# Comparison operands in PSUM, seven segments, and other moves in a scatter kernel

**Profiler page.** One profiled execution on the slowest core, in us unless ns is written; L12 is line 12 of the kernel. 1 busy time (PEld: TensorE's weight loads), 2 busy tenths in 40 slices (PEclk: granted clock), 3 DMA queues, 4 the chain that ended last, 5 costly groups with the idle time before them and its releaser, 6 DMA issues.

```text
span 4154.2 us, 88652 instructions
## 1 busy us (share of the span) xinstructions
PE 2787.4 (67%) x20072; PEld 2057.3 (50%) x20072; DVE 2505.4 (60%) x10175; ACT 1752.4 (42%) x5717; POOL 3045.1 (73%) x3143
## 2 busy tenths in 40 slices
PE   6576728888888766666666662077888888764267
PEld 4355516655555444444444441066666665564256
DVE  7466728877777533333333331088888887786398
ACT  6343713477777544444444441033444447300003
POOL 5777777777777777777777777777777777777760
PEclk9777958899999755555555555577777889887689
DMA  7999884411111111111111111333333431364354
GB/s 296 341 382 381 329 296 119 120 26 26 26 26 26 27 26 26 27 26 26 26 27 26 26 27 26 75 111 113 113 112 114 116 97 27 106 188 125 103 171 128
DMA packets 501095, 457.55 MB, mean 110 GB/s; under 512 B 154282, under 2 KB 472532, under 8 KB 500692
## 3 DMA queue, kind: packets, MB, share of 16 engines
q1 hardware_dynamic: 227124, 250.46, 18.3%
q10 hardware_dynamic: 173824, 154.15, 11.9%
q0 software_dynamic: 100000, 51.40, 5.5%
HBM read 223.10 MB, written 231.02 MB: 109 GB/s over the span
## 4 chain that ended last, share of the span: by engine, by line
POOL 35%; PE 19%; issue 17%; DMA 11%; DVE 10%; ACT 5%; SPq 2%; POOLq 1%; DVEq 0%; ACTq 0%
POOL sorted_rows L481 35%; PE start_ps L541 7%; ACT start_sb L674 5%; DMA position<-ahead 5%; DMA sorted_rows<-edges,position 5%; DVE peak_ps L873 4%; PE misc_ps L574 4%; DVE raised L856 2%; PE place_ps L547 2%; PE place_ps L549 2%; PE same_ps L515 2%; SPq L360 1%; PE same_ps L518 1%; PE hot_t_ps L502 1%; DVE picked L801 1%
## 5 line engine op out<-in xcount | busy, mean ns | idle before, releaser
L481 POOL DMA_INDIRECT sorted_rows<-edges,position x3125 | 3036.2, 972 | 984.4 <-issue 971.0
L674 ACT ACTIVATE start_sb<-start_ps 98x128 bf16<-98x128 f32 x3125 | 865.8, 277 | 1272.8 <-PE place_ps L549 574.8
L801 DVE CUSTOM_DVE_ANT_0 picked<-place_ps,hot_owner 128x128 bf16<-128x128 f32 x3125 | 884.6, 290 | 726.5 <-PE place_ps L549 652.8
L541 PE MATMUL start_ps<-hot_owner,hot_block 128*98 128x128 bf16 x3125 | 890.9, 285 | 528.1 <-ACT start_sb L674 461.6
L547 PE MATMUL place_ps<-start_sb,lent 98*128 98x128 bf16 x3125 | 793.3, 254 | 555.5 <-DVE rank_f L801 551.0
L541 PEld LDWEIGHTS start_ps<-hot_owner,hot_block 128*98 128x98 bf16 x3125 | 433.5, 139 | 1129.3 <-ACT start_sb L674 1053.2
L574 PE MATMUL misc_ps<-win,ident_f 128*128 128x224 f32 x2688 | 680.8, 416 | 222.8 <-DMA win<-sorted_rows 120.7
L549 PE MATMUL place_ps<-hot_owner,lent 128*128 128x128 bf16 x3125 | 799.3, 256 | 0.0
L574 PEld LDWEIGHTS misc_ps<-win,ident_f 128*128 128x128 f32 x2688 | 601.4, 231 | 262.4 <-issue 123.2
L547 PEld LDWEIGHTS place_ps<-start_sb,lent 98*128 98x128 bf16 x3125 | 387.1, 124 | 609.2 <-DVE rank_f L801 593.3
L518 PE MATMUL same_ps<-lent 98*128 98x128 bf16 x3125 | 631.0, 258 | 0.0
(11 more groups left out here) (85 smaller groups left out, 1611.4 us busy)
## 6 DMA issues: line engine op xcount, KB each, us to landing
sorted_rows<-zeros SPq DMA_DIRECT2D x110, 1568.0 KB, 17.3
win<-sorted_rows ACTq DMA_DIRECT2D x56, 1456.0 KB
edges<-in_edge_attr SPq DMA_DIRECT2D x625, 80.0 KB
sorted_rows<-edges,position POOLq DMA_INDIRECT x3125
win<-sorted_rows ACTq DMA_DIRECT2D x28, 1232.0 KB
win<-sorted_rows ACTq DMA_DIRECT2D x14, 1568.0 KB
win<-sorted_rows ACTq DMA_DIRECT2D x14, 896.0 KB
win<-sorted_rows SPq DMA_DIRECT2D x14, 896.0 KB
```

Source lines behind the costliest of these rows:

```text
L481: nc.gpsimd.indirect_dma_start(out=rows[:, :], out_offset=bass.IndirectOffsetOnAxis(ap=position[:, t:t + 1], axis=0), in_=edges[:, k, j * ...
L541: nc.tensor.matmul(start_ps[0:BLOCKS, 0:P], hot_block[:, t, :], hot_owner[:, t, :], start=False, stop=False, skip_group_check=True).then_i ...
L674: nc.scalar.activation(start_sb[:, j, :], start_ps[0:BLOCKS, 0:P], ACT.Copy)\
L801: nc.vector.tensor_tensor_reduce(out=picked[:, j, :], in0=place_slot(j), in1=hot_owner[:, t, :], scale=1.0, scalar=0.0, op0=ALU.mult, op1= ...
```

**Starting point.**

| | before |
|---|---|
| median time | 4158.01 us |
| profiled execution: own time / span | 4156.02 us / 4154.2 us |
| GpSimd busy | 3045.1 us (73%), 3143 instructions |
| TensorE / VectorE / ScalarE busy | 67% / 60% / 42% |
| first scatter starts / last scatter ends | 41.42 us / 4030.24 us |
| comparison for `hot_owner` (640 elements per partition) / `hot_block` (490) | 487 ns / 410 ns, 625 of each |
| maximum step with the PSUM tile (448 elements) | 629 ns |
| `raise` of 7 ranks / of 8 ranks (last segment) | 1791 ns / 2024 ns |
| period of one step of the last segment | 6.83 us |

**Computes.**

```python
seg_sum = segment_sum(edge_attr, src)                  # 12500 x 32
seg_max = segment_max(edge_attr, src)
cnt = segment_sum(ones, src)
seg_mean = seg_sum / max(cnt, 1); seg_max = where(cnt > 0, seg_max, 0)
h = concat([seg_sum, seg_max, seg_mean, u[0]], axis=1)  # 12500 x 97
h = relu(h @ W1 + b1)                                   # 12500 x 128
out = x + h @ W2 + b2                                   # 12500 x 64
```

**Change tried.** The comparisons no longer take a bfloat16 row of counts in SBUF, but a row of even counts in PSUM (fp32), each broadcast to two columns; the second copy of each id has 1 subtracted instead. The masks of the folds lie in the PSUM columns of the running maximum, one mask and one `raise` for all ranks of a half instead of two of each, and the running maximum begins with a copy. There are seven segments, the last with 3 chunks and 7 ranks. b2 is added to x between the folds of the fourth and the fifth segment, and read from PSUM. The last segment's sums are added to `run_sum` on VectorE instead of TensorE. TensorE does five filler matmuls ahead of the last segment. The six loads of weights are issued by ScalarE's queue instead of SyncE's. Six more planes are filled.

```diff
-SEGMENTS = [(4, 8, 1), (13, 14, 1), (66, 39, 3), (27, 22, 2), (11, 13, 1), (4, 8, 1)]
+SEGMENTS = [(4, 8, 1), (13, 14, 1), (67, 39, 3), (26, 22, 2), (8, 11, 1), (4, 8, 1), (3, 7, 1)]
-FILL_CHUNKS = 17
+FILL_CHUNKS = 18
...
-        beyond = peak_ps[:, 2 * COLS:BANK_COLS]
+        evens = peak_ps[:, 2 * COLS:2 * COLS + P // 2]
...
-            sp.dma_start(w1_sb[:, :], w1[0:CAT, :]).then_inc(weights_loaded, 16)
             ...
+            act.dma_start(w1_sb[:, :], w1[0:CAT, :]).then_inc(weights_loaded, 16)
             ...
-            nc.scalar.activation(owner_2[:, :, :], owner.unsqueeze(2).to_broadcast([P, TILES, 2]), ACT.Copy)
+            nc.scalar.activation(owner_2[:, :, 0], owner, ACT.Copy).then_inc(owner_paired, 1)
+            nc.scalar.activation(owner_2[:, :, 1], owner, ACT.Copy, bias=-1.0).then_inc(owner_paired, 1)
...
+                def warm_up():
+                    pe.wait_ge(sum_folded, q * (PAIRS * 2) + (pair_base[LAST] * 2 + 2))
+                    pe.wait_ge(edges_sent[GROUPS - 1], q * (CHUNKS * 16 * GROUP) + CHUNKS * 16 * GROUP)
+                    for _ in range(5):
+                        nc.tensor.matmul(misc_ps[:, :], ident_f[:, :], zeros[:, 0:BANK_COLS], start=True, stop=True)
...
-                    nc.tensor.matmul(last_sums[h], ident_f[:, :],
-                                     run_sum[:, f * SLOTS:(f + 1) * SLOTS, :].rearrange("p b f -> p (b f)"),
-                                     start=True, stop=False)
...
-            nc.vector.tensor_copy(iota_b[:, :], iota_i[:, :]).then_inc(const_cast, 1)
+            nc.vector.tensor_scalar(evens, iota_i[:, 0:P // 2], 2.0, None, ALU.mult).then_inc(const_cast, 1)
...
                         hot[:, a:z, :].rearrange("p t (v w) -> p t v w", w=2),
                         ids[:, bass.ds(at * CHUNK + a, z - a), :].unsqueeze(2).to_broadcast([P, z - a, pairs, 2]),
-                        iota_b[:, 0:values].rearrange("p (v w) -> p v w", w=2).unsqueeze(1)
-                        .to_broadcast([P, z - a, pairs, 2]), ALU.is_equal)
+                        evens[:, 0:pairs].unsqueeze(1).unsqueeze(3).to_broadcast([P, z - a, pairs, 2]), ALU.is_equal)
...
-                    half = depth[s] // 2
-                    raise_part(s, h, col, r, 0, half, steps).then_inc(unit_step, 1)
-                    dve.wait_ge(unit_step, steps + 2)
-                    raise_part(s, h, col, r, half, depth[s], steps + 2).then_inc(win_raised, 1)
+                    mask = peak_ps[:, h * 128:h * 128 + depth[s] * SLOTS].rearrange("p (r b) -> p r b", b=SLOTS)
...
+                    if a == 0:
+                        nc.vector.tensor_copy(peak, raised[:, :, 0, :]).then_inc(unit_step, 1)
...
+                    nc.vector.tensor_tensor(sums, sums, last_sums[h].rearrange("p (b f) -> p b f", f=FEAT), ALU.add)\
+                        .then_inc(sums_added, 1)
...
-                run_folds(dve, q, fold)
+                run_folds(dve, q, fold, [FOLDED_EARLY])
                 dve.wait_ge(x_loaded, q * (16 * (len(X_SPANS) + 1)) + 16 * (len(X_SPANS) + 1))
-                dve.wait_ge(edges_sent[GROUPS - 1], q * (CHUNKS * 16 * GROUP) + CHUNKS * 16 * GROUP)
-                nc.vector.tensor_tensor(x_sb[:, :].rearrange("p (b n) -> p b n", n=NODE_OUT),
-                                        x_sb[:, :].rearrange("p (b n) -> p b n", n=NODE_OUT),
-                                        b2_sb[:, :].unsqueeze(1).to_broadcast([P, BLOCKS, NODE_OUT]), ALU.add)\
+                dve.wait_ge(sum_folded, q * (PAIRS * 2) + (pair_base[FOLDED_EARLY + 1] * 2 + 2))
+                nc.vector.tensor_copy(peak_ps[:, 0:NODE_OUT], b2_sb[:, :]).then_inc(bias_moved, 1)
+                dve.wait_ge(bias_moved, q * 2 + 1)
+                x_blocks = x_sb[:, :].rearrange("p (b n) -> p b n", n=NODE_OUT)
+                nc.vector.tensor_tensor(x_blocks, x_blocks,
+                                        peak_ps[:, 0:NODE_OUT].unsqueeze(1).to_broadcast([P, BLOCKS, NODE_OUT]), ALU.add)\
                     .then_inc(x_biased, 1)
                 dve.wait_ge(x_biased, q + 1)
+                dve.sem_inc(bias_moved, 1)
+                run_folds(dve, q, fold, range(FOLDED_EARLY + 1, LAST))
```

More of the change, by code:

```diff
@@ L56, in build @@
     LAG_STORE = 5
-    EARLY_END, MIDDLE_END, LATE_END = 4, 12, 18
+    EARLY_END, MIDDLE_END, LATE_END = 4, 12, 19
     EARLY, MIDDLE, REMAIN = [(z - a) * FILLS for a, z in ((1, EARLY_END), (EARLY_END, MIDDLE_END), (MIDDLE_END, LATE_END))]
@@ L88, in build @@
     last_steps = 1 + len(levels(depth[LAST]))
-    pair_steps = [6 + d for d in depth[:LAST]] + [2 * last_steps]
-    step_base = [sum(ROUNDS * parts[j] * pair_steps[j] for j in range(s)) for s in range(SEGS + 1)]
-    STEPS = step_base[SEGS]
+    pair_steps = [3 + d for d in depth[:LAST]] + [2 * last_steps]
+    step_base = [1 + sum(ROUNDS * parts[j] * pair_steps[j] for j in range(s)) for s in range(SEGS + 1)]
+    STEPS = step_base[SEGS] - 1
     HALF_LAST = depth[LAST] // 2
-    assert HALF_LAST * 2 == depth[LAST]
     src_view = src.rearrange("(p t) -> p t", p=P)
@@ L109, in build @@
         iota_i = sb("iota_i", [P, P], I32)
-        iota_b = sb("iota_b", [P, P], BF16)
         iota_f = sb("iota_f", [P, RANKS], FP32)
@@ L180, in build @@
         peak = peak_ps[:, 0:2 * COLS].rearrange("p (h n) -> p h n", h=2)
-        beyond = peak_ps[:, 2 * COLS:BANK_COLS]
-        assert -(-DEPTH // 2) * SLOTS <= BANK_COLS - 2 * COLS
+        evens = peak_ps[:, 2 * COLS:2 * COLS + P // 2]
+        assert 2 * COLS + P // 2 <= BANK_COLS and DEPTH * SLOTS <= 128
         last_masks = [peak_ps[:, h * 128:h * 128 + depth[LAST] * SLOTS] for h in range(2)]
@@ L226, in build @@
         passes_ready = sem("passes_ready")
+        bias_moved = sem("bias_moved")
         x_biased = sem("x_biased")
+        sums_added = sem("sums_added")
         sums_taken = sem("sums_taken")
@@ L340, in load_half, with run_folds @@
                 .then_inc(win_loaded[h], 16)
-        def run_folds(eng, q, fold, begin_fold=None):
-            for of in range(FOLDED_EARLY, LAST):
+        def run_folds(eng, q, fold, folds, begin_fold=None):
+            for of in folds:
                 if begin_fold is not None:
@@ L416, in load_last @@
                     sp.wait_ge(win_raised, p * 2 + (f % 2 + 1))
-                    if f < 2:
-                        sp.wait_ge(unit_summed, p * 2 + (f % 2 + 1))
+                    sp.wait_ge(unit_summed, p * 2 + (f % 2 + 1))
                     load_half(sp, LAST, f, 0, f % 2)
@@ L596, in _ @@
                 nc.tensor.transpose(most_ps, most_p[:, :], ident_f[:, :]).then_inc(most_turned, 1)
-                run_folds(pe, q, fold)
+                def warm_up():
[3 more added lines that the diff above has]
+                        nc.tensor.matmul(misc_ps[:, :], ident_f[:, :], zeros[:, 0:BANK_COLS], start=True, stop=True)
+                run_folds(pe, q, fold, range(FOLDED_EARLY, LAST))
+                warm_up()
                 pe.wait_ge(mlp_prep, q * 4 + 4)
@@ L605, in sum_last @@
                     if f >= 2:
-                        pe.wait_ge(sums_taken, q * HALVES + (f - 1))
-                        pe.wait_ge(means_taken, q * HALVES + (f - 1))
-                    nc.tensor.matmul(last_sums[h], ident_f[:, :],
-                                     run_sum[:, f * SLOTS:(f + 1) * SLOTS, :].rearrange("p b f -> p (b f)"),
-                                     start=True, stop=False)
+                        pe.wait_ge(sums_added, q * HALVES + (f - 1))
                     for r in range(HALF_LAST):
-                        last = nc.tensor.matmul(last_sums[h], ident_f[:, :], paired[:, h, r, :], start=False,
-                                                stop=(r == HALF_LAST - 1))
+                        last = nc.tensor.matmul(last_sums[h], ident_f[:, :], paired[:, h, r, :], start=(r == 0),
+                                                stop=(r == depth[LAST] - HALF_LAST - 1))
+                    for r in range(2 * HALF_LAST, depth[LAST]):
+                        last = nc.tensor.matmul(last_sums[h], ident_f[:, :], win[:, h, r, :], start=False, stop=True)
                     last.then_inc(unit_summed, 1)
@@ L657, in _ @@
             end = end_register(act, "act_end")
+            act.dma_start(w1_sb[:, :], w1[0:CAT, :]).then_inc(weights_loaded, 16)
+            act.dma_start(w1_u[:, :], w1[CAT, :].rearrange("(h o) -> h o", o=1)).then_inc(weights_loaded, 16)
+            act.dma_start(b1_sb[:, :], b1.rearrange("(h o) -> h o", o=1)).then_inc(weights_loaded, 16)
+            act.dma_start(u_sb[:, :], u[0:1, :].to_broadcast([HID, 1])).then_inc(weights_loaded, 16)
+            act.dma_start(w2_sb[:, :], w2[:, :]).then_inc(weights_loaded, 16)
+            act.dma_start(b2_sb[:, :], b2.rearrange("(o n) -> o n", o=1).to_broadcast([P, NODE_OUT]))\
+                .then_inc(weights_loaded, 16)
             act.wait_ge(split_done, 3)
```

(62 more changed lines are left out.)

**Predicted.** The prediction took GpSimd's back-to-back scatters to bound the kernel and summed 4158 - 26 (scatters) - 2.5 (fills) - 1.5 (b2) - 4 (last segment) = 4124 us. Range: 4104 to 4151 us, 8 times in 10.

**Effect.** Change in run time: -0.19%.

The changed kernel takes 4147.11 us (median of 20 runs, 4137.03 to 4159.24) against 4156.47 us for the kernel before (20 runs, 4153.23 to 4160.53). The ratio is 0.9981, with a 95% interval of 0.9972 to 0.9990: faster by 0.2%. The forecast was 4124 us, with a range from 4104 to 4151 us: the time lies inside the range, but the gain is 9 us where 34 us were forecast.

What follows compares the result with a forecast made beforehand.

Steps and rivals of the forecast that it cites:

- GpSimd bounds the kernel: Whole kernel: 3125 scatters run back to back, 41.4 to 4030.2 us; other engines' work counts only if it delays or outlasts them.
- Comparisons with one operand in PSUM shorten the scatters, 26 us: Scatter stage: undisturbed pitch of 1.263 us would save 42 us; small operations with two SBUF operands stay, so 26 us counted.
- The fills begin earlier, 2.5 us: Kernel start: six weight loads leave the queue ahead of the fills, which gate the first scatter; it comes about 2.5 us earlier.
- b2 off the end of the path, 1.5 us: Kernel end: the b2 addition of 6.68 us leaves the path, but it covered the last window's load; 1.5 us counted.
- The last segment, seven ranks for eight, 4 us: Last segment: one rank fewer saves some 0.3 us in each of 14 VectorE steps, 4 us.
- Starts about 84 us before the last scatter and needs some 78, so it fits: New fold of 8 ranks near the end: starts about 84 us before the last scatter, needs some 78, adds no time.
- The way to slower: VectorE: comparisons cost 2 to 3.5 us more per chunk, ranking loses its lead or last fold outlasts scatters; 4175 us, slower 0.06.

**Why the forecast had the direction and missed the size.**

**Main cause.** The change let GpSimd's scatters end 42.8 us earlier and gave 38.1 us of this back as a new wait. VectorE makes the comparisons by which the edges are ranked, and it folds each segment of edge chunks once that segment's rows have landed. This row of work had become the longer path: the last fold ended 46.6 us behind the last scatter. With the same work, but the third segment's fold begun three chunks later, so that VectorE stood still for 90 us instead of 185, the kernel took 4103.58 us instead of 4147.11. With one chunk moved out of the third segment (66 instead of 67) it took 4112.34 us, with the six segments of before 4113.09 us. So the new cut into seven segments cost 34 us as it was made, and with the one chunk moved back it costs nothing.

**GpSimd bounds the kernel.** Right for the kernel before, where the last long wait of VectorE is one for scattered rows, and no longer right for the one after. The scatters run back to back in both, but the last segment follows the last scatter by 8.5 us before and by 46.6 us after. It was close before, too: the last fold ahead of the last segment ended 1.7 us behind the last scatter.

**Comparisons with one operand in PSUM shorten the scatters, 26 us.** The mechanism was right, the size too small: the last scatter ended 42.8 us earlier. With the two-byte comparisons put back the last scatter started at 4023.3 instead of 3986.5 us, so 37 us belong to them. With the same fp32 counts moved to SBUF the mean scatter rose from 958 to 1004 ns and the time to 4259 us, although the comparisons themselves took nearly the same time (825 and 665 ns against 816 and 660). It is where the operand lies that counts, not how fast the comparison is. The forecast had kept 16 of 42 us back for the small operations with two SBUF operands, without a row for it. They are worth next to nothing: after the change the pitch was 1.26 us even in the busiest ranking, and the 3125 scatters together last only 0.3 us longer than 3125 times their median of 958 ns. The forecast also gave 4150 us as the time if the comparisons do not lengthen the scatters. The measured 4147 us lies near it, but by chance: they do lengthen them.

**The fills begin earlier, 2.5 us.** They did (2.32 instead of 4.74 us), but the first scatter started at 40.80 instead of 41.42 us, and in the six other kernels with the same start between 41.0 and 41.5 us. The term was too large because the place in the queue was not the limit: the same 15.0 MB had to move in the first 42 us, at a mean of 357 GB/s in both kernels, and a fill took 20.9 us from issue to landing instead of 17.3.

**b2 off the end of the path, 1.5 us.** The addition took 6.69 us at its new place, where VectorE had no time to spare. With the third segment's fold begun three chunks later, where the folds are in time, the last segment starts 7.0 us after the last scatter's start, against 9.4 before: 2.4 us, near the forecast. VectorE waits 7.4 us there for the first window of the last segment, so the addition had indeed covered that load.

**The last segment, seven ranks for eight, 4 us.** It was 8.5 us: 107.0 against 115.5 us. A step takes 6.43 instead of 6.83 us, which is 5 us in 13 steps, near the forecast but for other reasons. With the six segments of before and eight ranks in the last one, a step took 7.13 us. So the missing rank saves 0.70 us a step, and the other edits there, the sums added by VectorE among them, cost 0.30. The other 3 us are one step of the kernel before that took 9.61 us; the longest one after took 7.23. What shortened it was not tried, the five filler matmuls included.

**"Starts about 84 us before the last scatter and needs some 78, so it fits".** This is the step that failed. The fold of 8 ranks took 84.1 us (3949.99 to 4034.09) and could start only 37.5 us before the last scatter ended. The forecast took the start from when the rows would be there and not from when VectorE would be free. Its time for the rows was right: with the third segment's fold begun three chunks later, VectorE stood waiting for them, the fold started 87.2 us before the last scatter ended, and it fitted.

To see when VectorE is free, its work had to be added up from the stretch in which it last stood still. The trace of before shows that place: a wait of 153 us between 2480 and 2760 us, and after it no long one until 3820 us.

- The gate, the moment at which the third segment's fold can begin, did not move with the scatters. This fold stands at chunk 95 and needs all rows of the third segment. With 67 chunks instead of 66 the wait was 184.9 instead of 153.2 us and ended at 2695.3 us, as before the change (2694.7), although the last scatter ended 43 us earlier. Put back, that one chunk brought the last segment forward by 28 us, and the median time by 35.
- The ranking from there took 917.9 us instead of 894.1. With the two-byte comparisons it took 861.0 us. So the slower comparisons (816 and 660 ns instead of 487 and 410, which is 2.9 us per chunk) cost 57 us of it, and the other edits saved 33. The forecast had this price of 2 to 3.5 us per chunk, but only for its way to slower and not for the start of the new fold.
- Behind the ranking come 421 us of work: 220.8 us for the fold of 22 ranks (231.3 before), 116.0 for the b2 addition and the fold of 11 ranks, 84.1 for the new fold. From the end of the ranking at 3613.2 us this gives 4034.1 us. Only the 92 us wait between the folds had been there to take the new work, and the scatters' own gain took 43 us of that away.

**The way to slower.** The forecast named the last fold outlasting the scatters, at 4175 us, and left it out of the sum. It happened, but cost 38 us against a gain that the forecast had also underrated, so that the kernel was still faster by 0.2%. That the time fell inside the stated range is luck. Two errors of opposite sign stand behind it: the gains on GpSimd and in the last segment were 19 us larger than forecast (42.8 + 8.5 against 28.5 + 4), and the end of the folds was 40 us worse (38.1 lost against 1.5 won).

**What stays open.** The changed kernel spreads over 22 us (4137 to 4159), the one with 66 chunks in the third segment over 18 us; those whose folds are in time spread less: under 2 us with the fold begun three chunks later and with the six segments of before, 4 us with these segments and the two-byte comparisons, 7 us in the kernel before. So the wide spread was seen only where VectorE's folds set the end. Which of its many short waits, for windows and for TensorE's sums, varies was not tried. Nor was it tried what faster sums on TensorE are worth: they are part of the chain at the end, and VectorE waits for them for 15.4 us in all between 3618 and 4034 us.

**What to carry to other kernels.**

When an engine that runs back to back from start to end gets faster, the next path is found by adding up the other engines' work from the last place where they stood still for long, and every wait there is slack that the speed-up eats from both sides. A cut of the work into segments moves the gates as well as the amounts: here one chunk of 125 in the wrong segment cost 28 us at the start of the last segment, and starting one fold three chunks later was worth 44 us of the time. Check both before counting a new piece of work as hidden.

**What the runs showed of the hardware.**

A comparison on VectorE with both tensors in SBUF lengthens a GpSimd scatter that begins while it runs, and by a measure that hardly varies: in the run with the fp32 counts in SBUF the median scatter of this kind grew by 0.13 us less than what was left of the comparison. The 55 scatters that began in the first 40 ns of a comparison kept their time, and so did those that began before it. The scatters take 970 ns on average with two-byte comparisons of 487 and 410 ns put back into the changed kernel, 1004 ns with fp32 comparisons of 825 and 665 ns, and 958 ns with one tensor in PSUM. VectorE hardly pays for it: the fp32 comparison for `hot_owner` took 825 against 816 ns. The two-byte comparison with both operands in SBUF is the faster one for VectorE (487 against 816 ns for 640 elements per partition), so the choice is a trade: 0.58 us more per group of five tiles on VectorE (both comparisons) against 12 ns less per scatter on GpSimd, 0.06 us for the five.
